# Attention and mixture-of-experts block on one core: batch 0's chain first, batch 3's projections in batch 0's tail, batch 0's shift by a selection product

## The chip, the cores and the metric

The kernel runs on one core of a Trainium2 chip. The metric is the device time of one execution in microseconds (us); lower is better. TensorE (PE) does matrix products into PSUM, VectorE (DVE) and ScalarE (ACT) read PSUM and SBUF, GpSimd (POOL) reads and writes SBUF alone, and SyncE (SP), ACT and POOL issue the transfers, which 16 DMA engines carry.

## The reference

Input `x` is 4 batches of 256 rows of 256 channels, and each batch has its own context of 64 channels, of which the first 256 rows are used by the causal mask.

```python
x = x + xattn(layernorm(x), ctx, Wq, Wkv, Wout)   # 16 heads of 16, causal softmax(q k / 4) v
x = x + ffn(layernorm(x), ...)                    # 16 experts of 176, top 4, 128 slots each,
                                                  # and a shared expert of 352
```

## The kernel before

Every engine runs a program written by hand; nothing reorders it. Semaphores tie the engines, and TensorE's order stands in `pe_order()`.

For each batch b there are these steps. `k`, `x`, `q`, `v` are TensorE's steps on the projections: keys, turning the normalised rows `xn`, queries, values. Queries and keys are float32 in PSUM; ACT and DVE (`split`, on POOL too for batches 1 to 3, `last_parts`) write each as three bfloat16 parts, SP stores the parts to memory (`store_parts`, 384 KB) and loads them back as rows (`load_rows`): 96 rows of 8 KB for the keys and 96 for the queries, in the combination of parts whose products add up to float32 scores. A row is one channel of one head group in one partition. Three row buffers hold batches 0 to 2; batch 3 reuses buffer 0.

The 12 steps `("s", b, u)` (L1207, L1210) make scores of which DVE takes the row maxima (L820). `shift_parts` splits the negative maxima into three parts on DVE, `("shift", b)` turns them on TensorE (L1221), ACT copies them to `shift_t` and sends them by DMA into three more partitions of `q_rows` (L626, `send_shift`), where the keys have ones. The steps `("st", b, g, u)` (L1237, L1242) then make the transposed scores, shift included, in a product over 99 partitions; ACT takes exponentials, POOL masks (`causal`), and `("o", b, g)` multiplies by the values. In `pe_order()` each `("st", b, ...)` is followed by an `("s", b + 1, ...)`. After the last group comes the batch's tail: `shift` of the next batch, `ot`, `at`, `wo`, with work from `TAIL_FILL[b]` between them. Of batch 0 that table was empty; batch 3's projections stood between the `s` steps of batch 0 and after `("shift", 0)`.

`KEEP_BUSY` puts products of ones (L1134) ahead of a step; they are issued in any case and wait for nothing of their own. The lines of SP's queue after the rows of batch 2 load the output and shared-expert weights (1.07 MB), then batch 3's rows, then the weights of the first expert group (four times 352 KB and 176 KB). POOL sets constants at the start; among them are `memset` of `v_ones` (L468) and of 32 partitions of `k_rows` (L470).

Of the kernel before, what the change touches and what calls it, by code (L numbers as in the profile page):

```python
# [12 lines left out]
P = 128  # L13
# [6 lines left out]
GH = 4  # L20
# [17 lines left out]
Q_PARTS = ((0,), (0,), (0, 1), (1, 2))  # L38
K_PARTS = ((0, 1, 2), (0, 1), (0,))
# [16 lines left out]
    ((), (), (), (), ()),  # L56
# [9 lines left out]
KEEP_BUSY = {("k", 0): 11, ("q", 0): 3, ("x", 1): 2, ("s", 0, 0): 8, ("shift", 0): 7}  # L66
# [12 lines left out]
def pe_order():  # L79
# [3 lines left out]
    def proj(b):  # L83
        steps.extend([("k", b), ("x", b), ("q", b), ("v", b)])

    for b in range(ROW_BUFS):
        proj(b)
    for u in range(3 * NG):
        steps.append(("s", 0, u))
        if u in (1, 4, 7):  # L90
            steps.append(({1: "x", 4: "k", 7: "v"}[u], 3))
    steps.extend([("shift", 0), ("q", 3)])
# [82 lines left out]
def build(nc, x, ctx_t, wq_t, wkv_t, wo_t, gate_t, w_gu, w_dn, sw_gu, sw_dn, out):  # L175
# [7 lines left out]
    with ExitStack() as ctx:  # L183
# [3 lines left out]
        def sem(name):  # L187
            return ctx.enter_context(nc.semaphore(name))
# [6 lines left out]
        mask_b = sb("mask_b", [P, P], BF16)  # L195
        slot_iota = sb("slot_iota", [P, CAP, NT], BF16)
# [120 lines left out]
        shift_in = [sem(f"shift_in{i}") for i in range(2)]  # L317
# [21 lines left out]
        def rows_of(eng, k, b):  # L339
            d, rows, runs = (k_parts_d, k_rows, K_PARTS) if k == "k" else (q_parts_d, q_rows, Q_PARTS)  # L340
            eng.wait_ge(stored[k][b], 16)
            src = d[b].rearrange("a (d h) x -> (a d) (h x)", d=HD)
            row = 0
            for run in runs:
                n = HD * len(run)
                eng.dma_start(rows[row:row + n, b % ROW_BUFS].rearrange("r h t -> r (h t)"),
                              src[HD * run[0]:HD * run[0] + n]).then_inc(rows_in[k][b], 16)
                row += n
# [5 lines left out]
        def _(sp):  # L354
            sp.dma_start(xs[:, 0:QT, :], x[0].rearrange("(t p) c -> p t c", p=P)).then_inc(x_in[0], 16)
            sp.dma_start(lat[:, 0, :], ctx_t[0, :, 0:S]).then_inc(lat_in, 16)
            sp.dma_start(wkv[:], wkv_t).then_inc(wkv_in, 16)
# [11 lines left out]

            def load_rows(b):  # L370
                if b >= ROW_BUFS:

                    t_ring.wait(sp, ("st", b - ROW_BUFS, NG - 1, 2))
                rows_of(sp, "k", b)
                if b >= 1:
                    rows_of(sp, "q", b)
# [33 lines left out]

            store_parts(3)
            load_rows(3)
            for e in group(0):
                load_gate_up(e)
                load_down(e)
            store_normalised(0)
            t_ring.wait(sp, ("st", 1, NG - 1, 2))
            for e in group(1):
                load_down(e)
            store_normalised(1)  # L420
            t_ring.wait(sp, ("st", 2, NG - 1, 2))
            for e in group(1):
                load_gate_up(e)
# [20 lines left out]
        def _(pool):  # L444
# [9 lines left out]
            def constant(ins):  # L454
# [13 lines left out]
            link(nc.gpsimd.memset(v_ones[:, :, :, :, HD:], 1.0))  # L468

            constant(nc.gpsimd.memset(k_rows[SPLIT_ROWS:P].rearrange("r b h t -> r (b h t)").bitcast(F32),  # L470
                                      1.0 + 0x3F80 / 2 ** 23))
            constant(nc.gpsimd.memset(zero_rows[:], 0.0))
# [26 lines left out]
            last_parts(2)  # L499

# [22 lines left out]
            for b in range(B):  # L523
                if b == 0:
                    last_parts(3)
                if b == 1:

                    pool.dma_start(xn2_d[T:T + CAP], zero_rows[:]).then_inc(zeros_stored, 16)
# [43 lines left out]
        def _(act):  # L572
# [44 lines left out]
            def send_shift(b):  # L617
                m_ring.wait(act, ("shift", b))
                if b >= 2:
                    act.wait_ge(shift_in[b % 2], 16 * (b // 2))  # L620
# [5 lines left out]
                act.dma_start(q_rows[SPLIT_ROWS:ROWS, b % ROW_BUFS],  # L626
                              shift_t[:, b % 2, :]).then_inc(shift_in[b % 2], 16)
# [54 lines left out]

            act.wait_ge(consts, 1)
# [6 lines left out]
            std_of(1)  # L690
            copy_v(0)
            copy_k(1)
            copy_x(1)
            std_of(2)
            std_of(3)
            copy_q(1)
            rows_of(act, "q", 0)
            copy_v(1)
            copy_k(2)
            copy_x(2)  # L700
            copy_q(2)
            copy_v(2)
            copy_x(3)
            copy_k(3)
            copy_v(3)
            send_shift(0)
            load_table(ACT.Exp)
            copy_q(3)
# [45 lines left out]
        def _(dve):  # L754
# [162 lines left out]
            def choose(batches, n):  # L917
# [13 lines left out]
                dve.wait_ge(consts, 7)  # L931
# [108 lines left out]
            normalise(1)  # L1040
            stats_of(2)
            stats_of(3)
            split(1, 0, "k")
            split(1, 1, "q")
            normalise(2)
            split(2, 0, "k")
            split(2, 1, "q")
            normalise(3)
# [3 lines left out]
            split(3, 0, "k")  # L1052
            split(3, 1, "q")
# [78 lines left out]
        def _(pe):  # L1132
# [93 lines left out]
            def scores_t(b, g, u):  # L1226

                job = ("st", b, g, u)
                if g == 0 and u == 0:
                    pe.wait_ge(shift_in[b % 2], 16 * (b // 2 + 1))  # L1230
                t_ring.begin(pe, job)
                bank = t_ring.bank(job)
                k, q = k_rows[0:ROWS, b % ROW_BUFS], q_rows[0:ROWS, b % ROW_BUFS]
                if u < 2:
                    for j in range(2):
                        h = GH * g + 2 * u + j
                        last = nc.tensor.matmul(bank[:, S * j:S * j + S], k[:, h, 0:P], q[:, h, :],  # L1237
                                                start=True, stop=True)
                else:
                    for j in range(GH):  # L1240
# [240 lines left out]
```

## Time and profile before

| | us |
|---|---|
| median of 3 runs | 244.89 (244.51 to 246.12) |
| profiled execution, own time | 244.86 |
| its span in the trace | 243.1 |
| TensorE busy | 191.7 (79%) |
| VectorE, GpSimd, ScalarE busy | 128.2, 89.9, 76.2 |

The span is what the trace covers; 1.8 us of the profiled execution lie around it. Times below are from the span's start. A busy TensorE may run at either of its clock levels, so its share says little of how much work it could still take; the chain of waits says what set the end.

### The profile page before, as it was taken

The page shows a single profiled execution, that of the slowest core. Times are in us where ns is not written, and L with a number is a line of the kernel's source. Part 1 is how long each engine was busy: PE and PEld are TensorE (multiplying, and loading weights), DVE is VectorE, ACT ScalarE, POOL GpSimd, SP SyncE. Part 2 cuts the span into 40 slices and gives each one's busy share as a digit, 9 for nine tenths or more (in the row PEclk, how much of TensorE's full clock was granted, in tenths as well). Part 3 has the DMA queues.
Part 4 walks back from the last instruction along what each step waited for, and adds up shares of the span by engine and source line. Part 5 has one row for each costly group of instructions (what it writes and reads, how often), then busy time and mean ns, then how long its engine had stood idle before and what let it go on. Part 6 is the DMA issues. An engine that isn't in the chain of part 4 may idle for free.

```text
span 243.1 us, 3730 instructions
## 1 busy us (share of the span) xinstructions
PE 191.7 (79%) x1311; PEld 136.6 (56%) x1311; DVE 128.2 (53%) x354; ACT 76.2 (31%) x165; POOL 89.9 (37%) x119
## 2 busy tenths in 40 slices
PE   8297699846986298999998789899999999997000
PEld 3165445424654265875686458677778887765000
DVE  3955645842752089459936563686745555323000
ACT  2132211132640057237515760252123332331000
POOL 7701337023560043105301520005135878877610
PEclk9887758995997569999999999999979999999555
DMA  5318997994069931300391101895121545544556
GB/s 175 105 65 197 241 220 206 175 273 150 3 131 246 372 112 43 126 0 3 96 319 35 43 0 46 287 266 175 45 85 47 78 76 87 84 67 50 62 72 119
DMA packets 17373, 30.26 MB, mean 124 GB/s; under 512 B 2188, under 2 KB 11692, under 8 KB 16588
## 3 DMA queue, kind: packets, MB, share of 16 engines
q1 hardware_dynamic: 13248, 22.47, 33.6%
q0 software_dynamic: 3744, 6.69, 15.1%
q10 hardware_dynamic: 364, 0.89, 1.7%
q8 instruction: 10, 0.16, 0.3%
q14 instruction: 7, 0.06, 0.1%
HBM read 21.15 MB, written 9.83 MB: 127 GB/s over the span
## 4 chain that ended last, share of the span: by engine, by line
PE 42%; DVE 16%; DMA 16%; issue 11%; POOL 9%; ACT 2%; POOLq 0%; DVEq 0%; ACTq 0%
DMA q_rows<-shift_t 8%; PE s_ps L1335 6%; PE m_ps L1351 5%; DMA out<-y_rows,tok_i 5%; DVE top L820 4%; PE m_ps L1186 4%; PE s_ps L1210 4%; PE s_ps L1207 3%; PE o_ps L1255 3%; POOL out L554 3%; DVE xn L792 3%; POOL odd_d L554 3%; PE t_ps L1237 2%; PE m_ps L1293 2%; POOL k_parts L542 2%
## 5 line engine op out<-in xcount | busy, mean ns | idle before, releaser
L494 POOL TENSOR_SCALAR_AFFINE_SELECT probs<-probs 128x256 f32<-128x256 f32 (+1 forms) x48 | 23.3, 486 | 60.8 <-ACT probs L606 59.0
L820 DVE TENSOR_REDUCE top<-s_ps 128x2 f32<-128x512 f32 (+1 forms) x48 | 32.1, 686 | 18.6 <-PE s_ps L1210 18.2
L606 ACT ACTIVATE probs<-t_ps 128x512 f32<-128x512 f32 x48 | 27.7, 597 | 23.0 <-PE t_ps L1237 20.3
L1335 PE MATMUL s_ps<-xn_t,sgu 128*128 128x256 f32 (+1 forms) x96 | 23.5, 385 | 0.0
L1237 PE MATMUL t_ps<-q_rows,k_rows 99*128 99x256 bf16 x64 | 13.6, 307 | 10.5 <-DMA q_rows<-shift_t 10.2
L1210 PE MATMUL s_ps<-k_rows,q_rows 96*128 96x128 bf16 (+1 forms) x128 | 20.4, 270 | 0.0
L1207 PE MATMUL s_ps<-mask_b,ident_b 128*128 128x256 bf16 (+1 forms) x48 | 17.4, 362 | 2.7 <-DVE top L820 2.4
L1335 PEld LDWEIGHTS s_ps<-xn_t,sgu 128*128 128x128 f32 (+1 forms) x96 | 16.5, 181 | 3.4 <-issue 0.6
L1210 PEld LDWEIGHTS s_ps<-k_rows,q_rows 96*128 96x128 bf16 x128 | 13.1, 113 | 4.7 <-issue 2.7
L554 POOL DMA_INDIRECT out<-y_rows,tok_i x8 | 12.8, 1599 | 4.7 <-DMA out<-y_rows,tok_i 3.2
L542 POOL DMA_INDIRECT xn<-xn_d,tok_i x4 | 4.3, 1068 | 25.3 <-DVE tok_i L992 24.4
L1018 DVE TENSOR_TENSOR e_mid<-s_ps,e_act 128x176 f32<-128x176 f32 x16 | 5.5, 341 | 15.3 <-ACT e_act L647 14.2
L554 POOL DMA_INDIRECT odd_d<-y_rows,tok_i x8 | 12.6, 1574 | 2.5 <-issue 2.5
L1237 PEld LDWEIGHTS t_ps<-q_rows,k_rows 99*128 99x128 bf16 x64 | 5.5, 108 | 14.2 <-DMA q_rows<-shift_t 11.3
L1186 PE MATMUL m_ps<-xn_t,wq 128*128 128x256 f32 x32 | 11.4, 516 | 1.9 <-ACT xn_t L592 1.6
L1351 PE MATMUL m_ps<-sdn,s_mid 128*128 128x256 f32 (+1 forms) x48 | 12.0, 388 | 1.0 <-DVE attn L843 0.8
L647 ACT ACTIVATE e_act<-s_ps 128x176 f32<-128x176 f32 x16 | 5.1, 318 | 24.2 <-PE s_ps L1409 22.6
L1428 PE MATMUL m_ps<-k_rows,e_mid_t 88*128 88x256 f32 x48 | 12.2, 379 | 0.0
L647 ACT ACTIVATE s_act<-s_ps 128x256 f32<-128x256 f32 (+1 forms) x12 | 4.6, 383 | 23.6 <-PE s_ps L1335 23.6
L1377 PEld LDWEIGHTS m_ps<-tok_vals,onehot 128*128 128x128 bf16 x160 | 11.0, 165 | 1.6 <-issue 0.6
L483 POOL TENSOR_TENSOR k_parts<-rest,k_parts 128x512 bf16<-128x512 f32 x3 | 3.5, 1153 | 21.6 <-DVE k_parts L804 12.9
L1026 DVE TENSOR_SCALAR y_rows<-m_ps,slot_w 128x256 f32<-128x256 f32 x16 | 7.7, 482 | 7.0 <-DMA out<-y_rows,tok_i 2.2
(166 smaller groups left out, 384.3 us busy)
## 6 DMA issues: line engine op xcount, KB each, us to landing
k_rows<-in_w_dn SPq DMA_DIRECT2D x12, 176.0 KB
k_parts_d<-k_parts SPq DMA_DIRECT2D x4, 384.0 KB, 4.7
q_parts_d<-q_parts SPq DMA_DIRECT2D x4, 384.0 KB, 4.0
k_rows<-k_parts_d SPq DMA_DIRECT2D x4, 384.0 KB, 5.1
q_rows<-q_parts_d SPq DMA_DIRECT2D x6, 256.0 KB, 7.8
wgu_early<-in_w_gu SPq DMA_DIRECT2D x4, 352.0 KB
q_rows<-in_w_gu SPq DMA_DIRECT2D x4, 352.0 KB
v_ones<-in_w_gu SPq DMA_DIRECT2D x4, 352.0 KB
```

The costliest lines, as they stand in the source:

```text
L494: nc.gpsimd.affine_select(out=v, in_=v, compare_op=ALU.is_ge, fill=0.0, base=0, pattern=[[0, v.shape[1]], [1, P]], channel_multiplier=-1). ...
L554: nc.gpsimd.indirect_dma_start(out=(odd_d if e % 2 else out)[:, :], out_offset=bass.IndirectOffsetOnAxis(ap=tok_i[:, e:e + 1], axis=0), in ...
L606: t_ring.emptied(nc.scalar.activation(probs[:, g % 2, u, :], t_ring.bank(job)[:], ACT.Exp, scale=HD ** -0.5), job)
L820: s_ring.emptied(nc.vector.tensor_reduce(dst, src, AX.X, ALU.max), job)
L1186: last = nc.tensor.matmul(m_ring.bank(job)[:, S * m:S * m + S], wq[:, c, P * m:P * m + P], xn_t[:, S * c:S * c + S], start=(c == 0), stop= ...
L1207: nc.tensor.matmul(masked, ident_b[:], mask_b[:].unsqueeze(1).to_broadcast([P, len(heads), P]), start=True, stop=False, skip_group_check=True)
L1210: last = nc.tensor.matmul(bank[:, keys * j:keys * j + keys], q_rows[0:SPLIT_ROWS, b % ROW_BUFS, h, P * qt:P * qt + P], k_rows[0:SPLIT_ROWS ...
L1237: last = nc.tensor.matmul(bank[:, S * j:S * j + S], k[:, h, 0:P], q[:, h, :], start=True, stop=True)
L1335: last = nc.tensor.matmul(s_ring.bank(("gu", b, c))[0:size, S * half:S * half + S], sgu[:, hc, half, at:at + size], xn2_t[:, hc, S * b:S * ...
L1351: last = nc.tensor.matmul(m_ring.bank(("shared", b))[:, H * qt:H * qt + H], s_mid[0:size, c, P * qt:P * qt + P], sdn[0:size, c, :], start= ...
L1377: last = nc.tensor.matmul(m_ring.bank(job)[:, n * j:n * j + n], onehot[:, e % HOTS, :, t], tok_vals[:, t, e, lo:hi], start=(t == 0), stop= ...
L1428: last = nc.tensor.matmul(m_ring.bank(job)[:, 0:H], e_mid_t[:, e % 2, c, :], wdn[e // EG][:, e % EG, c, :], start=(c == 0), stop=(c == 1))
```

## The change

1. POOL: the memsets of `v_ones`, `zero_rows` and `k_rows` go behind `last_parts(2)`. A constant `sel_b` (48 x 16, ones where row modulo 16 equals the head) is made in their place.
2. SP loads the rows of the queries of batch 0 too (ACT did), ahead of the stores of batch 1. The four loads of a batch's query rows become three: part 0 three times in one DMA and part 1 twice in one DMA, by a source of step 0, then part 2. ACT's queue takes the first two small loads (`lat`, `wkv`).
3. TensorE: the projections come in another order, `v` of batch 2 goes into the `s` steps, and batch 3's `x`, `k`, `v`, `q` go into batch 0's tail; the splits on DVE, the copies on ACT and `last_parts(3)` on POOL go with them, and so do three POOL DMAs (zeroing 1.4 MB) that stand behind `last_parts(3)`.
4. Batch 0's shift isn't sent by DMA. Its transposed scores are a product over 96 partitions and, added in PSUM, a product of `shift_t` (48 partitions) with one column of `sel_b` taken 128 times.
5. SP: the first expert group's loads go ahead of batch 3's stores and rows; batch 3's rows and the later expert loads wait for the shift's DMA (`after_shift`).

```diff
-Q_PARTS = ((0,), (0,), (0, 1), (1, 2))
+Q_PARTS = ((0, 3, 0), (1, 2, 0), (2, 1, 0))
-    ((), (), (), (), ()),
+    ((("x", 3), ("k", 3)), (("v", 3),), (("q", 3),), (), ()),
-KEEP_BUSY = {("k", 0): 11, ("q", 0): 3, ("x", 1): 2, ("s", 0, 0): 8, ("shift", 0): 7}
+KEEP_BUSY = {("k", 0): 9, ("q", 0): 3, ("x", 1): 2, ("s", 0, 0): 12, ("shift", 0): 7}
...
+                for k, d, rows, runs in (("k", k_parts_d, k_rows, K_PARTS), ("q", q_parts_d, q_rows, Q_PARTS)):
+                    sp.wait_ge(stored[k][b], 16)
+                    src = d[b].rearrange("a (d h) x -> a d (h x)", d=HD)
+                    row = 0
+                    for first, n, step in runs:
+                        part = src[first:first + n] if step else src[first:first + 1].to_broadcast([n, HD, NH * S])
+                        sp.dma_start(rows[row:row + HD * n, b % ROW_BUFS].rearrange("r h t -> r (h t)"),
+                                     part).then_inc(rows_in[k][b], 16)
...
+                if b not in shift_sent:
+                    return
...
+                n = ROWS if sent else SPLIT_ROWS
...
+                    if not sent:
+                        last = nc.tensor.matmul(v, sel_b[:, h:h + 1].to_broadcast([3 * NH, P]),
+                                                shift_t[:, b % 2, query:query + width], start=False, stop=True)
```

SP's queue of batch 1, before (the rows of keys and of queries):

```order
L368 DMA q_parts_d<-q_parts 128x3x512 [waits low_ready]
L346 DMA k_rows<-k_parts_d 48x4096 [waits k_stored1]
L346 DMA k_rows<-k_parts_d 32x4096
L346 DMA k_rows<-k_parts_d 16x4096
L346 DMA q_rows<-q_parts_d 16x4096 [waits q_stored1]
L346 DMA q_rows<-q_parts_d 16x4096
L346 DMA q_rows<-q_parts_d 32x4096 x2
L368 DMA k_parts_d<-k_parts 128x3x512 [waits low_ready]
```

and the same place now:

```order
L355 DMA q_parts_d<-q_parts 128x3x512 [waits low_ready]
L375 DMA k_rows<-k_parts_d 48x4096 [waits k_stored1]
L375 DMA k_rows<-k_parts_d 32x4096
L375 DMA k_rows<-k_parts_d 16x4096
L375 DMA q_rows<-q_parts_d 48x1x4096 [waits q_stored1]
L375 DMA q_rows<-q_parts_d 32x1x4096
L375 DMA q_rows<-q_parts_d 16x4096
L355 DMA k_parts_d<-k_parts 128x3x512 [waits low_ready]
```

The key loads are the same; the query loads are three, and the sizes shown are those of the destination (the sources of the first two are 3x16x4096 and 2x16x4096 with step 0 over the copies).

TensorE at the start of batch 0's transposed scores, before:

```order
L1221 MATMUL m_ps<-ident_b,shift 48x128 x2
L1186 MATMUL m_ps<-xn_t,wq 128x256 x4
L1237 MATMUL t_ps<-q_rows,k_rows 128x256 x2
L1207 MATMUL s_ps<-mask_b,ident_b 128x512
L1210 MATMUL s_ps<-k_rows,q_rows 128x128 x4
L1237 MATMUL t_ps<-q_rows,k_rows 128x256 x2
```

and now:

```order
L1228 MATMUL m_ps<-ident_b,shift 48x128 x2
L1254 MATMUL t_ps<-q_rows,k_rows 128x256
L1257 MATMUL t_ps<-shift_t,sel_b 128x256
L1254 MATMUL t_ps<-q_rows,k_rows 128x256
L1257 MATMUL t_ps<-shift_t,sel_b 128x256
L1214 MATMUL s_ps<-mask_b,ident_b 128x512
L1217 MATMUL s_ps<-k_rows,q_rows 128x128 x4
```

Batch 3's query product has left this place, and each product of rows is followed by one with the selection.

## Rows read from the trace of the kernel before

**Rows 1.** The page, part 2: 40 slices of the span, tenths (clock, DMA).

```profile
PEclk9887758995997569999999999999979999999555
DMA  5318997994069931300391101895121545544556
```

**Rows 2.** The chain of waits in order of time: start, us, what.

```profile
5.28 5.51 DVE xn L792 x2
...
34.34 3.52 PE s_ps L1134 x8
...
49.80 6.88 DMA q_rows<-shift_t
...
57.33 0.43 PE s_ps L1207
...
71.75 11.51 DMA q_rows<-shift_t
```

**Rows 3.** Timeline of POOL and DVE, 5 to 20 us: start, us, instruction.

```profile
5.02 5.21 POOL L470 MEMSET k_rows<- 32x6144 f32 x1
...
5.28 5.50 DVE L792 TENSOR_SCALAR xn<-xs,mv,rstd 128x256 f32<-128x256 f32 x2
...
18.14 0.73 DVE L792 TENSOR_SCALAR xn<-xs,mv,rstd 128x256 f32<-128x256 f32 x2
```

**Rows 4.** Timeline of 10 to 38 us: batch 0's queries, to its first scores.

```profile
10.84 1.12 PE L1175 MATMUL m_ps<-ident,xn 128*128 128x128 f32 x4 [4.74 <-DVE xn L792]
...
15.52 0.60 ACT L598 ACTIVATE q_parts<-m_ps 128x512 bf16<-128x512 f32 x1 [2.93 <-PE m_ps L1186]
...
18.05 0.37 SPq L368 DMA_DIRECT2D q_parts_d<-q_parts  x1
...
27.18 0.63 PE L1175 MATMUL m_ps<-ident,xn 128*128 128x128 f32 x4 [1.29 <-DVE xn L792]
...
37.66 0.57 PE L1207 MATMUL s_ps<-mask_b,ident_b 128*128 128x512 bf16 x1
```

**Rows 5.** DMA view, issues of 18.4 to 21 us: last figure us to landing.

```profile
q_parts_d<-q_parts SPq DMA_DIRECT2D x1, 384.0 KB, 2.9
k_rows<-k_parts_d SPq DMA_DIRECT2D x1, 384.0 KB, 5.5
k_rows<-k_parts_d SPq DMA_DIRECT2D x1, 128.0 KB, 6.1
```

**Rows 6.** DMA view, 102.30 to 102.75 us: packets, MB, share of 16 engines (shift alone).

```profile
q10 hardware_dynamic: 47, 0.02, 18.5%
```

**Rows 7.** DMA view, 25.35 to 25.80 us (first query rows, ACT's queue).

```profile
q10 hardware_dynamic: 18, 0.12, 67.0%
```

**Rows 8.** DMA view, 26.0 to 29.6 us (the other query rows of batch 0).

```profile
q10 hardware_dynamic: 121, 0.60, 94.4%
```

**Rows 9.** Timeline of TensorE, one group of batch 0's transposed scores at full clock.

```profile
64.03 0.39 PE L1237 MATMUL t_ps<-q_rows,k_rows 99*128 99x256 bf16 x2
64.26 0.27 PE L1207 MATMUL s_ps<-mask_b,ident_b 128*128 128x256 bf16 x1
...
65.14 0.39 PE L1242 MATMUL t_ps<-q_rows,k_rows 99*128 99x128 bf16 x4
65.54 0.28 PE L1207 MATMUL s_ps<-mask_b,ident_b 128*128 128x256 bf16 x1
```

**Rows 10.** Stretches: us, then busy us of PE, PEld, DVE, ACT, POOL; PEclk, DMA.

```profile
83.30:88.40 5.10, 5.10 (x31) 3.62 (x32) 2.74 (x5) 2.39 (x4) 1.44 (x3) 0.50 0.78 234
...
108.25:122.40 14.15, 13.37 (x152) 8.73 (x151) 12.34 (x35) 8.54 (x16) 5.80 (x12) 1.00 0.22 64
```

**Rows 11.** Timeline of 43 to 79 us: values and tail products, batch 0's last steps.

```profile
43.87 1.13 PE L1161 MATMUL m_ps<-wkv,lat 64*128 64x256 f32 x4
...
70.95 0.29 PE L1221 MATMUL m_ps<-ident_b,shift 128*48 128x128 bf16 x2
...
74.96 3.19 PE L1293 MATMUL m_ps<-wo,attn_t 128*128 128x256 f32 x8 [0.69 <-ACT attn_t L633]
```

More of the change, by code:

```diff
@@ L81, in pe_order @@
     steps = []
[L83 to L87, printed above, removed]
+    steps.extend([("k", 0), ("x", 0), ("q", 0), ("k", 1), ("v", 0), ("x", 1), ("q", 1), ("v", 1),
+                  ("k", 2), ("x", 2), ("q", 2)])
     for u in range(3 * NG):
         steps.append(("s", 0, u))
-        if u in (1, 4, 7):
-            steps.append(({1: "x", 4: "k", 7: "v"}[u], 3))
-    steps.extend([("shift", 0), ("q", 3)])
+        if u == 4:
+            steps.append(("v", 2))
+    steps.append(("shift", 0))
     for b in range(B):
@@ L316, in build @@
         rows_in = {k: [sem(f"{k}_rows_in{b}") for b in range(B)] for k in "kq"}
-        shift_in = [sem(f"shift_in{i}") for i in range(2)]
+        shift_in = [sem(f"shift_in{b}") for b in range(B)]
         shift_ready = sem("shift_ready")
@@ L337, in build @@
         GU_JOBS = list(GU)
[L339 to L348, printed above, removed]
+        shift_sent = range(1, B)
         block = ctx.enter_context(nc.Block())
@@ L368, in store_parts, with after_shift @@
                     sp.dma_start(d[b].rearrange("a p x -> p a x"), parts[k][:, b % 2]).then_inc(stored[k][b], 16)
+            def after_shift(b):
+                if b in shift_sent:
+                    sp.wait_ge(shift_in[b], 16)
+                else:
+                    m_ring.wait_emptied(sp, ("shift", b))
             def load_rows(b):
@@ L467, in _ @@
             constant(nc.gpsimd.tensor_copy(mask_b[:], cst[:]))
[L468 to L472, printed above, removed]
+            c16 = cst[0:3 * NH, 0:NH]
+            link(nc.gpsimd.memset(c16, 0.0))
+            for a in range(3):
+                link(nc.gpsimd.affine_select(out=c16, in_=c16, compare_op=ALU.not_equal, fill=1.0, base=-NH * a,
+                                             pattern=[[-1, NH]], channel_multiplier=1))
+            constant(nc.gpsimd.tensor_copy(sel_b[:], c16))
             def last_parts(b):
@@ L499, in _ @@
             last_parts(2)
+            link(nc.gpsimd.memset(v_ones[:, :, :, :, HD:], 1.0))
+            constant(nc.gpsimd.memset(zero_rows[:], 0.0))
+            constant(nc.gpsimd.memset(k_rows[SPLIT_ROWS:P].rearrange("r b h t -> r (b h t)").bitcast(F32),
+                                      1.0 + 0x3F80 / 2 ** 23))
             link(nc.gpsimd.memset(cst[:], 1.0))
@@ L702, in _ @@
             copy_v(2)
[L703 to L705 removed]
+            load_table(ACT.Exp)
             send_shift(0)
[L707 to L708 removed]
             filling = {"x": copy_x, "k": copy_k, "q": copy_q, "v": copy_v, "x2": copy_x2, "gu": gu_act}
```

69 lines of the change are left out of this document (37 added, 32 removed).

## The prediction

> **What bounds the kernel now.** I read the page's slices first, then the chain, then the stretches in which the chain waits for something other than TensorE. The slices show a TensorE clock that dips in the first half and again at the end, and DMA engines at 9 tenths from the third to the tenth slice and around the thirteenth [rows 1]. The chain names what held the first 83 us: 5.51 us of DVE on two normalisations, 3.52 us of idle products ahead of the first scores, and two waits for the 24 KB transfer of a shift, 6.88 us before batch 0's transposed scores and 11.51 us before batch 1's [rows 2], which begin at 83.30 (the stretch of [rows 10] starts there). Behind 83.30 the chain is products and DVE work, then routing and the experts, whose order is unchanged; so I follow the change up to that point (call it S1, the start of batch 1's transposed scores) and carry the difference to the end. The profiled execution took 244.86 us, 0.03 under the median of 244.89, with 1.8 us around its span; its own time is the base.
>
> **POOL's memsets.** The two normalisations of batch 0 took 5.50 us while POOL's memset of `k_rows` ran from 5.02 to 10.23; batch 1's, with POOL idle, took 0.73 [rows 3]. With the memset behind `last_parts(2)` they end at about 6.0 instead of 10.8: 4.77 us, on the path, since batch 0's queries wait for them. In their new place (an estimated 26 to 33 us) the memsets lie beside DVE's row maxima, which read PSUM; DVE's small shift operations come later, beside POOL's short constants, and I add 0.4 us. Price if the memset still met one of them: up to 4.8 us.
>
> **Batch 0's queries and first scores.** From the turning of `xn` to ACT's copy of the queries took 10.84 to 15.52, 4.7 us, and from there to the store 2.5 us, to 18.05 [rows 4]. The turning took 1.12 us there and 0.63 in batch 2 [rows 4]: TensorE had idled 4.7 us and no longer does, so I take 3.8 for 4.7. The store is then at 6.0 + 3.8 + 2.5 = 12.3, 5.7 earlier. The first scores began at 37.66 [rows 4] because TensorE came to them in order. Now: 4.8 less for the normalisation, about 2.0 less for `v` of batch 2, which goes behind them, about 1.3 less for the wait of batch 2's turning (1.29) [rows 4], which stands ahead of a split no more, and about 1.0 more for four more idle products (0.44 us each, 3.52 for eight [rows 2], or half of that if the clock has risen by then). That is 30 to 31 by TensorE; the clock may take off one or two. I take 30.
>
> **The query rows.** This is the dearest term, and the trace of before shows it only by analogy. The sources of the first two loads now have 3 and 2 as their outermost count, where they had 16 or 32. The one transfer of before with so small an outermost count is the shift's: 3 destination rows. In a stretch in which it ran alone its queue filled 18.5% of 16 engines [rows 6], that is 2.96 engines: it ran on three. A key load of 48 rows, beside it in the queue, has no such limit: it lands 5.5 us after its issue among two others and a store [rows 5]. So I expect the 48-row query load on 3 engines and the 32-row one on 2. Which ones the trace doesn't show; if a split starts from the same engine each time, two engines get 16 + 16 + 1 = 33 rows of 8 KB per batch; if the two loads lie apart, 17. I take 33, and the other end goes to the rivals.
>
> The Trainium skill ("DMA: Bandwidth & Descriptors", "Why a DMA increments its semaphore by 16 and not by 1") says that the slowest dimension that isn't 1, on both sides, decides how many engines a DMA uses, and that these are the lowest-numbered ones; its rules for kernel authors name a leading broadcast of step 0 as a way to lose engines. By it the count is 33; with 17 the sum would be that of the second rival. The trace agrees on the three engines, and no run so far shows which.
>
> A row's price: 18 packets of ACT's queue, 0.12 MB, took 67.0% of 16 engines over 0.45 us [rows 7], 4.8 us of engine time, 25 GB/s for one engine, or 0.33 us for 8 KB. With all rows in flight it was 0.60 MB in 94.4% of 16 engines over 3.6 us [rows 8], 11 GB/s, 0.74 us a row. Three engines at 25 GB/s ask for 75 GB/s, far under the 167 GB/s (0.60 MB in 3.6 us) that the queue moved in that stretch [rows 8], so I take 0.33, nearer the free end; 33 rows are 10.9 us, and 24.4 at the dear end.
>
> So: batch 0's queries are stored at 12.3 + 2.9 = 15.2 [rows 5]; its key rows, issued from about 12.7, keep the engines until about 18 to 19 (6.1 us for the third load [rows 5]); the query rows end at about 29, no later than TensorE's 30. Batch 1's stores, issued at about 16 and 20 on the same queue, wait on the loaded engines behind these rows, 1.2 us each (half of 2.9 is transfer), so SP, which waits for them before it issues the next rows, issues the keys at 30.5 (5.5 us, to 36) and the queries at 32, whose 33 rows run until 47 or, with keys that pass faster, 45. I take 46. Batch 2's come likewise at about 65, before S1.
>
> **From the scores to S1.** Batch 0's scores to its transposed scores took 37.66 to 56.7, of which 6.88 was the shift's transfer, now gone, and about 0.7 DVE's waits behind batch 3's products: 11.5 remain, and 30 + 11.5 = 41.5. The first product goes, then batch 1's first scores, at 57.33 before [rows 2], wait for its rows: 46, a gain of 11.3 us. The wait idles TensorE, so the next units start at the low clock (0.50, the 1.2 GHz level), as they did behind the wait at 83.30 [rows 10].
>
> From there to the product of the next shift (57.33 to 70.95) [rows 2, 11] is 13.6 us. The selection adds 32 products: a pair of 256 columns took 64.03 to 64.26, four of 128 columns 65.14 to 65.54 less a short wait [rows 9], so 2 x 0.23 + 0.36 = 0.82 a group, 3.3 for four groups, 3.4 with a few at the low clock; bounds 0 (all in waits for DVE) and 5 (low clock throughout, and no weight load hidden). Batch 3's `x` and `k` ahead of the last `o` add 0.63 + 1.13 [rows 4, 11], of which some 0.6 fall in a wait for POOL: 1.2. So the shift's product is at 46 + 13.6 + 3.4 + 1.2 = 64.2. The tail took from 70.95 to 78.15 [rows 11], 7.2 us, with 2.0 us of waits and 3.19 us of `wo` at the low clock; `v` (1.13) and `q` (about 2) fill the waits and keep the clock, so `wo` takes about 1.7: 7.2 + 3.1 - 1.5 - 1.0 = 7.8, to 72.0. The shift's transfer is sent at about 65 beside the weights that SP issued from 50 on, whose share on the loaded engines comes behind batch 2's query rows and lasts until about 73. In both rows of before the shift came only when earlier loads were through (6.88 and 11.51 us) [rows 2], so I put S1 at 73.
>
> The Trainium skill says in the same page ("Queues, rings and completion order") that an engine takes packets of its queues in turn. By that the shift would pass the weights and S1 be at 72, the sum 1 us lower; the 6.88 us of the row speak against it.
>
> S1 at 73 for 83.30 is 10.3 us. Batch 1's first units ran at 0.50 behind a gap of 5 us; batch 2's, which followed the tail at once, at 1.00, the 2.4 GHz level [rows 10]. The 5.1 us of low clock shrink to about 2.8, where DVE (2.74 busy) is next: 2.3. **Sum:** 244.86 - 10.3 - 2.3 = 232.3; I predict **232**.
>
> POOL's part of batch 3 and its three DMA issues (about 2.4 us) now stand before batch 1's masks; they end about 2 us into those steps, and the first `o` needs the masks 4.6 us in, so I count nothing; cover gone, 1 to 2 us. Batch 3's rows would land at about 90, for a use at about 95; the experts' loads have tens of us to spare.
>
> **The rivals.** First, the forecast, 227 to 241 (rows at 0.31 to 0.45 us, 4.6 us for each 0.07; selection 0 to 5). Second, the broadcast loads spread, or lie on different engines: batch 1's rows come at about 38 and don't bind, the transposed scores run from 41.5, S1 is at 42.1 + 13.6 + 3.4 + 1.2 - 2 + 7.8 = 66, the time 225 (219 to 227). For it: nothing in the trace shows a broadcast source from memory; against it: the three engines of [rows 6]. Third, slower: rows at 0.74 us. Batch 0's query rows end at 42.5, batch 1's at about 73, S1 at about 73 + 18.2 + 7.8 = 99, the time 258; it decides from the point where two times 33 rows cost 12 us more than taken, 0.51 us a row. For it: the dear rows [rows 8]; against it: so few engines ask for so little. Fourth, the change does what it says but the wait only moves: batch 3's rows, late on the same two engines, hold batch 2's stage by 8 us or more, 240 to 246.
>
> **Chances.** Forecast 0.68, second 0.14, third 0.10, fourth 0.08. The range, 220 to 242, takes in the forecast, nearly all of the second and a part of the fourth. A change of 1% (2.4 us) is about what a measurement of this kernel can tell from none (its runs spread by 0.7%). Faster by more needs a time under 242.4: 0.84; within 1%: 0.06; slower: 0.10.
>
> **What the profile of the changed kernel would show.** Batch 0's normalisations at 0.73 us; q stores at about 12; ranges of 10 us in which only two or three DMA engines work (a DMA share of 0.12 to 0.2) and the query loads landing 11 to 13 us after issue; TensorE waiting for `q_rows` of batch 1 at about 42 to 46; no wait of 5 us for a shift; the first units of batch 1's stage at full clock. I am wrong if the query loads land in 6 us (second rival) or take over 17 (third), or if batch 2's stage waits for batch 3's rows.

## The result, and the profile after

The changed kernel takes 260.09 us (median of 10 runs, 257.82 to 262.61) where the kernel before took 244.53 beside it: a ratio of 1.0635, 95% interval [1.0579, 1.0691]. It is slower by 6.4%; the forecast was 232, faster by 5%. Executions of one kernel can differ by some per cent: medians and ranges here take in all timed ones, ratios only those within 1.5% of the fastest. The profiled execution of the changed kernel took 255.6 us (span 253.9), less than each of the ten timed ones; all rows of it below are of that execution. Compared with the profiled execution of before, 244.86, it lost 10.7 us, and the rows account for that number; no trace shows the further 4.5 us up to the median.

The page's slices of the changed kernel (TensorE's granted clock and the DMA share, in tenths), against [rows 1]:

```profile
PEclk9979955955555569999999999999999999999655
DMA  6495166149475016921311930389321555554556
```

The clock is at half level from the ninth slice to the fourteenth; before, ahead of the last three slices, a 5 stood only in single ones. In the DMA row the fifth and the eighth slice have a 1, where before the engines were busy.

The timeline of VectorE (start, us, instruction), then of TensorE, against [rows 3, 4]:

```profile
5.39 0.73 DVE L801 TENSOR_SCALAR xn<-xs,mv,rstd 128x256 f32<-128x256 f32 x2
```

```profile
32.30 0.59 PE L1214 MATMUL s_ps<-mask_b,ident_b 128*128 128x512 bf16 x1 [5.69 <-DMA q_rows<-q_parts_d]
```

The first normalisation is as short as forecast, and the first scores come 5.4 us earlier than before; but TensorE stood ready 5.69 us before its rows did. The chain of waits of the changed kernel names those rows, and what stood in line with them:

```profile
12.58 3.12 DMA q_parts_d<-q_parts
...
17.77 15.39 DMA k_parts_d<-k_parts
...
36.92 15.91 DMA q_rows<-q_parts_d
...
112.12 8.12 DMA q_rows<-shift_t
```

Batch 0's query store at 12.58 is right to 0.3 us. Batch 1's key store, 384 KB, takes 15.39 us to land behind batch 0's query rows (2.9 in [rows 5] for a store of that size), and batch 1's query rows then take 15.91. The view of waits says the same by engine (total, times, longest), SyncE's and TensorE's rows:

```profile
SPq L375 <- DMA k_parts_d<-k_parts: 26.8, 2, 15.5
```

```profile
PE s_ps L1214 <- DMA q_rows<-q_parts_d: 10.7, 2, 5.7
```

In the stretches in which TensorE waits for them, the DMA share (next to last figure) is that of three engines of 16 (0.18 x 16 = 2.9), and with 70 GB/s (last figure) each moves 24 GB/s, 0.34 us for a row of 8 KB:

```profile
25.00:30.00 5.00, 1.61 (x8) 0.52 (x6) 0.80 (x2) 0.00 (x0) 3.97 (x4) 1.00 0.18 70
45.00:50.00 5.00, 2.48 (x12) 0.91 (x10) 0.80 (x5) 0.97 (x2) 0.41 (x1) 0.98 0.17 65
```

Then comes what the forecast didn't have. Batch 0's stage runs from batch 1's first scores, which had waited until 52.96, to the product of the next shift, 86.78: 33.8 us, where before it took 13.6 (57.33 to 70.95) [rows 2, 11]. The stretches of the changed kernel (busy us of PE, PEld, DVE, ACT, POOL; then PEclk and DMA) over that stage, its first 5 us, and the two around the point where the clock rises:

```profile
52.96:86.78 33.82, 33.82 (x177) 14.93 (x177) 9.73 (x17) 8.91 (x16) 5.38 (x11) 0.50 0.62 152
```

```profile
53.00:58.00 5.00, 5.00 (x23) 2.30 (x24) 1.38 (x2) 0.79 (x2) 0.41 (x1) 0.50 0.64 141
...
88.00:93.00 5.00, 5.00 (x16) 3.82 (x16) 1.36 (x4) 0.60 (x1) 0.47 (x1) 0.50 0.25 84
93.00:98.00 5.00, 4.26 (x28) 3.30 (x27) 2.09 (x4) 1.77 (x4) 2.29 (x3) 1.00 0.05 18
```

TensorE is busy 33.82 of 33.82 us and waits for nobody: it is itself slow. The clock is granted at 0.50, the 1.2 GHz level, for all of the stage and 6 us more. The timeline shows how the products stand in it, first three at the start of batch 0's transposed scores, while the clock was still high, then three of the middle:

```profile
47.02 0.28 PE L1254 MATMUL t_ps<-q_rows,k_rows 96*128 96x256 bf16 x1 [0.47 <-ACT shift_t L631]
47.24 0.28 PE L1257 MATMUL t_ps<-shift_t,sel_b 48*128 48x256 bf16 x1
47.45 0.28 PE L1254 MATMUL t_ps<-q_rows,k_rows 96*128 96x256 bf16 x1
...
61.05 0.39 PE L1257 MATMUL t_ps<-shift_t,sel_b 48*128 48x256 bf16 x1
61.37 0.40 PE L1254 MATMUL t_ps<-q_rows,k_rows 96*128 96x256 bf16 x1
61.70 0.39 PE L1257 MATMUL t_ps<-shift_t,sel_b 48*128 48x256 bf16 x1
```

Starts lie 0.22 us apart at the high clock and 0.33 at the low one. In [rows 9] two products of 256 columns took 0.23 together at the high clock. So where a product of 48 partitions stands beside one of 96, each start comes about twice as late after the last as in the pairs of [rows 9]. Behind S1 (96.82 here) the rest takes 157.1 us to the end of the span, against 159.8 before.

### The profile page after: what moved, and what is told of

It reads as the page before. It is cut to its first block, busy times and chain, and to the rows that moved or that the text cites. A ratio compares the mean times of both kernels' runs of the same rounds, so it can differ in the third digit from the quotient of the medians.

```text
span 253.9 us, 3804 instructions
## 1 busy us (share of the span) xinstructions
PE 208.1 (82%) x1345; PEld 139.9 (55%) x1345; DVE 122.6 (48%) x354; ACT 76.5 (30%) x165; POOL 90.8 (36%) x124
## 4 chain that ended last, share of the span: by engine, by line
PE 39%; DMA 25%; DVE 11%; issue 9%; POOL 9%; SPq 2%; ACT 1%; POOLq 0%; ACTq 0%; DVEq 0%
DMA q_rows<-q_parts_d 6%; DMA k_parts_d<-k_parts 6%; DMA out<-y_rows,tok_i 5%; PE m_ps L1366 4%; PE t_ps L1254 4%; PE s_ps L1350 4%; PE o_ps L1270 4%; DMA q_rows<-shift_t 3%; PE t_ps L1257 3%; POOL out L561 3%; DVE top L829 3%; PE s_ps L1217 3%; POOL odd_d L561 2%; PE s_ps L1214 2%; PE m_ps L1308 2%
## 5 line engine op out<-in xcount | busy, mean ns | idle before, releaser
L1214 PE MATMUL s_ps<-mask_b,ident_b 128*128 128x256 bf16 (+1 forms) x48 | 18.7, 390 | 12.7 <-DMA q_rows<-q_parts_d 10.7
L1254 PE MATMUL t_ps<-q_rows,k_rows 99*128 99x256 bf16 (+3 forms) x128 | 24.4, 271 | 2.4 <-ACT probs L613 1.1
L1217 PE MATMUL s_ps<-k_rows,q_rows 96*128 96x128 bf16 (+1 forms) x128 | 24.4, 306 | 0.0
L1254 PEld LDWEIGHTS t_ps<-q_rows,k_rows 99*128 99x128 bf16 (+1 forms) x128 | 10.8, 103 | 10.2 <-issue 3.5
L1214 PEld LDWEIGHTS s_ps<-mask_b,ident_b 128*128 128x128 bf16 x48 | 4.9, 102 | 20.9 <-issue 13.5
L1217 PEld LDWEIGHTS s_ps<-k_rows,q_rows 96*128 96x128 bf16 x128 | 13.8, 118 | 4.5 <-issue 2.2
L1193 PE MATMUL m_ps<-xn_t,wq 128*128 128x256 f32 x32 | 10.3, 480 | 2.0 <-ACT xn_t L599 2.0
L1270 PE MATMUL o_ps<-probs,v_ones 128*32 128x256 f32 x128 | 12.0, 451 | 0.0
L1027 DVE TENSOR_TENSOR e_mid<-s_ps,e_act 128x176 f32<-128x176 f32 x16 | 5.4, 341 | 13.5 <-ACT e_act L659 12.4
```

The costliest lines, as they stand in the source:

```text
L1214: nc.tensor.matmul(masked, ident_b[:], mask_b[:].unsqueeze(1).to_broadcast([P, len(heads), P]), start=True, stop=False, skip_group_check=True)
L1217: last = nc.tensor.matmul(bank[:, keys * j:keys * j + keys], q_rows[0:SPLIT_ROWS, b % ROW_BUFS, h, P * qt:P * qt + P], k_rows[0:SPLIT_ROWS ...
L1254: last = nc.tensor.matmul(v, k[:, h, key:key + P], q[:, h, query:query + width], start=True, stop=sent)
L1270: nc.tensor.matmul(o_ps[32 * j:32 * j + 32, 0:S], v_ones[:, b, 0, GH * g + j, :], probs[:, g % 2, j // 2, S * (j % 2):S * (j % 2) + S], st ...
```

## The experiments

Twelve kernels ran. Each time stands beside runs of the kernel before on the same chip (244.53 to 244.66).

| kernel | us, median (runs) | ratio to before, interval |
|---|---|---|
| changed kernel | 260.09 (257.82 to 262.61) | 1.0635 [1.0579, 1.0691] |
| a1_four | 238.47 (233.46 to 245.06) | 0.9615 [0.9518, 0.9711] |
| a2_sel96 | 254.45 (252.26 to 258.15) | 1.042 [1.0336, 1.0504] |
| a3_both | 224.46 (223.32 to 225.46) | 0.9176 [0.9117, 0.9235] |
| a4_dma0 | 229.98 (228.32 to 231.97) | 0.9445 [0.9369, 0.9521] |
| b1_before_step0 | 253.52 (251.74 to 256.01) | 1.0339 [1.0263, 1.0416] |
| b2_grouped48 | 232.06 (221.45 to 238.75) | none given |
| b3_sel80 | 223.94 (222.48 to 224.60) | 0.9143 [0.9074, 0.9212] |
| b3_sel64 | 231.32 (230.94 to 239.98) | 0.9448 [0.937, 0.9526] |
| c1_before_memsets | 242.32 (238.45 to 244.35) | 0.984 [0.9787, 0.9892] |
| c2_proj3_early | 226.74 (225.72 to 228.79) | 0.9317 [0.9249, 0.9385] |
| c3_group0_late | 224.47 (217.88 to 228.51) | none given |
| c4_noguard | 222.33 (221.05 to 225.15) | 0.9077 [0.9007, 0.9148] |

### The two suspects, each undone alone and together

**a1_four**: the changed kernel with its query rows read by four loads, none of which reads a source twice.

```diff
-Q_PARTS = ((0, 3, 0), (1, 2, 0), (2, 1, 0))
+Q_PARTS = ((0, 1, 1), (0, 1, 1), (0, 2, 1), (1, 2, 1))
```

> The changed kernel with the query rows loaded by four DMAs without a step-0 source, as before the change; all else as changed. Theory (two separate costs): the query loads land in 5 to 8 us again, batch 0's first scores start near 30, batch 1's no longer wait for rows, but the stretch of batch 0's transposed scores still crawls at a granted clock of 0.50, because the selection products cause that; the time comes to 243 to 248. Rival A (the clock is low only because of the 5 us wait behind the rows): with the rows in time the clock rises within a few us and the selection costs about 3.4 us, the time comes to 223 to 229. Rival B (the loads are harmless): 257 to 262.

**a2_sel96**: the selection and the shift's columns padded with zeros from 48 to 96 partitions; the loads stay.

```diff
-        sel_b = sb("sel_b", [3 * NH, NH], BF16)
+        sel_b = sb("sel_b", [SPLIT_ROWS, NH], BF16)
...
-        shift_t = sb("shift_t", [3 * NH, 2, S], BF16)
+        shift_t = sb("shift_t", [SPLIT_ROWS, 2, S], BF16)
...
+            link(nc.gpsimd.memset(shift_t[:], 0.0))
...
-                        last = nc.tensor.matmul(v, sel_b[:, h:h + 1].to_broadcast([3 * NH, P]),
+                        last = nc.tensor.matmul(v, sel_b[:, h:h + 1].to_broadcast([SPLIT_ROWS, P]),
```

> The changed kernel with the selection product padded with zeros from 48 to 96 partitions, so that it spans as many partitions as the product ahead of it; the step-0 loads stay. Theory (weight loads are not hidden between products that span different numbers of partitions, and the clock stays low with them): pairs of 256 columns start 0.22 us apart at the low clock and not 0.33, the clock rises some 5 us into the stretch, the stretch shortens from 33.8 us to about 18, the time comes to 240 to 245. Rival C (the selection costs by its columns alone): nothing changes, 257 to 262.

**a3_both**: both edits.

> Both edits: four query loads and the selection on 96 partitions. Theory: the forecast without its two mis-sized terms, 222 to 229. Rival A the same; rival C: 243 to 248.

**a4_dma0**: a1_four with batch 0's shift sent by DMA, as before, and no selection product.

```diff
-        shift_sent = range(1, B)
+        shift_sent = range(B)
...
-                        if b == 1:
+                        if b == 0:
```

> The changed kernel with four query loads and without the selection: batch 0's shift goes by DMA again, as in the kernel before. Theory: no product of 48 partitions in the stretch, so the clock rises as in the kernel before; batch 0's stage waits 3 to 7 us for the shift's DMA and is otherwise short, the time comes to 228 to 234. Rival A: the same or 1 to 3 us more than the run with four loads and the selection; rival D (batch 3's projections in the tail cost the time): 240 or more.

With both edits the change does what it was taken to do: 224.46. Here are a3_both's products at the point shown above, and its stage:

```profile
41.80 0.28 PE L1255 MATMUL t_ps<-q_rows,k_rows 96*128 96x256 bf16 x1 [0.47 <-ACT shift_t L632]
41.91 0.27 PE L1258 MATMUL t_ps<-shift_t,sel_b 96*128 96x256 bf16 x1
42.02 0.27 PE L1255 MATMUL t_ps<-q_rows,k_rows 96*128 96x256 bf16 x1
```

```profile
42.24:56.61 14.37, 14.37 (x178) 10.65 (x175) 9.12 (x17) 9.51 (x17) 7.35 (x17) 1.00 1.02 245
```

The same products, with twice as many partitions in the selection, take 14.37 us instead of 33.82: starts are 0.11 us apart and the clock stays at 1.00.

a1_four fell between its theories' ranges and its runs spread over 11.6 us. In its profiled execution, which took 240.82 us, the rows come at once, but the stage is nearly as slow as in the changed kernel, so the clock stays low without the wait for rows too (against rival A):

```profile
41.25:73.41 32.16, 32.16 (x178) 14.28 (x177) 9.10 (x17) 9.51 (x17) 6.88 (x16) 0.53 0.57 147
```

a2_sel96 missed its range (240 to 245) by 9 us, although its stage shrank from 33.82 to 16.0 us (54.32 to 70.33). The two make the cleanest pair, since this stage too comes behind a wait for rows and runs at clock 0.50 at first; here are its first two stretches:

```profile
54.00:58.00 4.00, 3.68 (x25) 2.80 (x26) 1.38 (x2) 0.92 (x2) 0.41 (x1) 0.58 0.58 125
58.00:62.00 4.00, 4.00 (x53) 3.11 (x52) 2.77 (x4) 2.45 (x5) 2.08 (x4) 1.00 0.97 148
```

Padded products start 0.21 us apart while the clock is low (0.33 unpadded), and the clock is at 1.00 from 58 us on. Much of what the stage gained was lost again at two places in the timeline of TensorE:

```profile
79.11 3.35 PE L1309 MATMUL m_ps<-wo,attn_t 128*128 128x256 f32 x8 [3.50 <-issue]
...
110.69 0.61 PE L1255 MATMUL t_ps<-q_rows,k_rows 99*128 99x256 bf16 x2 [5.55 <-DMA q_rows<-shift_t]
```

The first wait has no name in the profile. `wo` was issued at 58.4, behind batch 2's query loads, and landed 20.6 us later, at 79.0; in a3_both it took 8.3 us. The second is the fourth rival's place: the shift of batch 2, sent at 97.59, lands only while batch 3's query rows are on their way (17.36 us from 95.53 in the chain), and the next product waits 1.72 us more for those rows. So neither repair shows its whole worth alone. By the ratios, of 244.5 us, the loads' repair gives 24.9 us and the selection's 5.3, both together 35.7.

a4_dma0 came out as expected, with the wait that the selection is there to remove:

```profile
48.26 0.58 PE L1254 MATMUL t_ps<-q_rows,k_rows 99*128 99x256 bf16 x2 [8.41 <-DMA q_rows<-shift_t]
```

By the ratios the selection as in a3_both is worth 6.6 us over it; as written, with 48 partitions (a1_four), it loses 4.2.

### The loads alone

**b1_before_step0**: the kernel before with only its query loads changed.

```diff
-Q_PARTS = ((0,), (0,), (0, 1), (1, 2))
+Q_PARTS = ((0, 0, 0), (1, 1), (2,))
...
+                if k == "q":
+                    part = d[b].rearrange("a (d h) x -> a d (h x)", d=HD)[run[0]:run[0] + 1]
+                    part = part.to_broadcast([len(run), HD, NH * S])
```

> The kernel before with one part of the change alone: its four query loads become the three of the change (the first query part read three times, the second twice, the third once). Theory L (a load whose source is read again is carried by 3 or 2 engines, at 0.40 us a row, so a batch's query rows take 33 rows x 0.40 = 13 us): batch 0's first scores at 40 to 42 us instead of 37.66, batch 0's shift rows (49.80 in before) land behind batch 2's query rows, and the time is 249 to 258. Rival C (before's order issues the rows so early that only batch 0's are waited for): 246 to 248.5. Rival N (the loads cost nothing here, and what they cost in the changed kernel comes from its order): 243.5 to 245.5.

253.52: theory L. These loads alone make the kernel before 3.4% slower, 8.3 us. The chain has batch 0's query rows at 17.99 us, and the first scores, at 37.66 in [rows 4], come at 43.73, later than the 40 to 42 expected. Batch 0's shift was not held up as expected: it took 4.75 us, for 6.88 before.

```profile
25.60 17.99 DMA q_rows<-q_parts_d
```

```profile
43.73 0.58 PE L1210 MATMUL s_ps<-mask_b,ident_b 128*128 128x512 bf16 x1 [5.38 <-DMA q_rows<-q_parts_d]
```

### What is dear in the selection

**b2_grouped48**: a1_four with each bank's score products first and its selection products behind them. In this order the kernel doesn't compute the block's result, so only its time is read.

```diff
                     last = nc.tensor.matmul(v, k[:, h, key:key + P], q[:, h, query:query + width],
...
-                    if not sent:
+                if not sent:
+                    for j, (h, key, query, width) in enumerate(units):
+                        v = bank[:, width * j:width * j + width]
                         last = nc.tensor.matmul(v, sel_b[:, h:h + 1].to_broadcast([3 * NH, P]),
...
```

> a1_four with the products of batch 0's stage in another order: in each bank first the 2 or 4 score products of 96 partitions, then the 2 or 4 selection products of 48, so that the partition count changes 24 times in the stage instead of 64. Theory S (the product after a change of the partition count waits for its weights, 0.12 us at the low clock, and the pauses keep the granted clock at 0.50): stage from 41.25 to 73.41 in a1_four shrinks to 15 to 24 us, the clock is at 1.00 for at least a part of it, time 225 to 233. Rival K (48 partitions themselves, in whatever order, keep the clock low): stage 29 to 33 us at 0.50, time 235 to 241.

**b3_sel80** and **b3_sel64**: a3_both with the padding ended at 80 and at 64 partitions.

```diff
+SEL = 80
...
-        sel_b = sb("sel_b", [SPLIT_ROWS, NH], BF16)
+        sel_b = sb("sel_b", [SEL, NH], BF16)
...
-        shift_t = sb("shift_t", [SPLIT_ROWS, 2, S], BF16)
+        shift_t = sb("shift_t", [SEL, 2, S], BF16)
...
```

> a3_both with its selection padded to 80 partitions instead of 96. Theory S1 (any difference of partition count between neighbouring products delays the weights): as a1_four, 256-column products 0.33 us apart at the low clock, stage 28 to 33 us, time 234 to 242. Rival H (only neighbours on the two sides of 64 partitions delay it; 80 and 96 don't): as a3_both, stage 14 to 16 us at clock 1.00, time 223 to 226.

> a3_both with its selection padded to 64 partitions instead of 96. Theories S1 (any difference) and H (the two sides of 64): as a1_four, stage 28 to 33 us, time 234 to 242. Rival M (48 is bad because it is no multiple of 32): as a3_both, 223 to 226.

The products of b3_sel80, then of b3_sel64:

```profile
40.98 0.28 PE L1256 MATMUL t_ps<-q_rows,k_rows 96*128 96x256 bf16 x1 [0.47 <-ACT shift_t L633]
41.09 0.28 PE L1259 MATMUL t_ps<-shift_t,sel_b 80*128 80x256 bf16 x1
41.21 0.27 PE L1256 MATMUL t_ps<-q_rows,k_rows 96*128 96x256 bf16 x1
```

```profile
41.20 0.28 PE L1259 MATMUL t_ps<-shift_t,sel_b 64*128 64x256 bf16 x1
41.41 0.28 PE L1256 MATMUL t_ps<-q_rows,k_rows 96*128 96x256 bf16 x1
```

And the stages, from batch 1's first score product to the product of the next shift, of b3_sel80, b3_sel64 and b2_grouped48:

```profile
41.43:55.92 14.49, 14.49 (x178) 10.72 (x175) 9.12 (x17) 9.52 (x17) 6.92 (x16) 1.00 1.03 238
```

```profile
41.83:62.47 20.64, 20.64 (x177) 11.25 (x176) 9.10 (x17) 9.51 (x17) 7.03 (x17) 1.00 0.94 233
```

```profile
39.30:55.96 16.66, 16.66 (x178) 9.51 (x177) 9.10 (x17) 9.51 (x17) 7.18 (x17) 1.00 1.04 251
```

80 beside 96 costs nothing (0.11 us apart); 64 beside 96 costs what 48 does (0.21). So neither any difference of partition count (S1) nor multiples of 32 (M) decides, but whether the two neighbours lie on different sides of 64 partitions (H), as far as these four counts beside 96 can tell. All three stages ran at clock 1.00, so they price the change of kind by itself: 20.64 less 14.49 is 6.15 us for 61 changes (one into and one out of each of the 30 selection products in this stretch, and one out of the last before it), 0.10 us each. b2_grouped48 has 23 such changes in its stretch; that gives 2.3 us, and its stage is 2.2 us longer than b3_sel80's. Its 16.66 us at clock 1.00 is theory S, and in this execution 48 partitions don't keep the clock low in whatever order (rival K); others of this kernel, up to 238.75 us, were not traced.

The Trainium skill ("TensorEngine Tiling (Array Packing)", "Tiling Modes") says that 64 rows are a mode of the array of their own and that changing the mode drains TensorE. The border and the fixed price agree, though no row of a trace names a mode.

What remains of the changed kernel's 33.82 us, 33.82 - 20.64 = 13.2, goes with the low clock. Some 1.6 us of it would come from a low start alone, which cost the padded selection that much (16.0 in a2_sel96, 14.37 in a3_both). b3_sel64 was expected at 234 to 242 with a stage of 28 to 33 us, and lies at 231.32; its profiled stage ran at 1.00 throughout, and one of its three timed runs took 239.98.

The traces narrow down what alternating kinds do to the clock. b3_sel64 and b2_grouped48 began the stage at 1.00 and kept it. The changed kernel began it at 0.50, and a1_four fell to 0.50 within a microsecond of its first transposed scores, as the spacing of its products shows:

```profile
40.41 0.28 PE L1257 MATMUL t_ps<-shift_t,sel_b 48*128 48x256 bf16 x1
40.62 0.37 PE L1254 MATMUL t_ps<-q_rows,k_rows 96*128 96x256 bf16 x1
40.92 0.39 PE L1257 MATMUL t_ps<-shift_t,sel_b 48*128 48x256 bf16 x1
```

Neither rose again while the selection lasted: its last product stands at 79.89 and 68.20, and the clock was back at 1.00 at 93.0 and 71.4. a2_sel96, padded, rose within 4 us of its first scores. So in these traces alternation keeps a low clock from rising; that it brings a high one down is not shown. Why the clock fell in a1_four, when TensorE's last pauses ahead of the stage (0.99 and 0.47 us) were those of b3_sel64 (1.00 and 0.47), and why it stayed low for 13 us behind the last selection product of the changed kernel, stays open.

### The other parts of the change

**c1_before_memsets**: the kernel before with GpSimd's three memsets moved behind `last_parts(2)`; TensorE's wait for them moves with them, from the first scores to the first transposed scores.

```diff
-            link(nc.gpsimd.memset(v_ones[:, :, :, :, HD:], 1.0))
-            constant(nc.gpsimd.memset(k_rows[SPLIT_ROWS:P].rearrange("r b h t -> r (b h t)").bitcast(F32),
-                                      1.0 + 0x3F80 / 2 ** 23))
-            constant(nc.gpsimd.memset(zero_rows[:], 0.0))
...
             last_parts(2)
+            link(nc.gpsimd.memset(v_ones[:, :, :, :, HD:], 1.0))
+            constant(nc.gpsimd.memset(k_rows[SPLIT_ROWS:P].rearrange("r b h t -> r (b h t)").bitcast(F32),
+                                      1.0 + 0x3F80 / 2 ** 23))
+            constant(nc.gpsimd.memset(zero_rows[:], 0.0))
```

> The kernel before with one part of the change alone: GpSimd's three memsets move behind its part of batch 1 and 2's splits. Theory G (the 4.77 us that VectorE loses at its first normalisation is on the path to the end, as the prediction counted it): normalisation 0.73 us, first scores at 33 to 34 instead of 37.66, time 239.0 to 241.5. Rival P (something else holds batch 0's rows or its transposed scores, 56.72, so that it is given back before batch 0's stage): first scores earlier, first transposed scores at 55 to 57, time 243 to 245.5. Rival M (the memsets, some 5 us of GpSimd, now stand beside the maxima on VectorE and slow them): 245.5 to 248.

The median is 242.32, between theory G and rival P, and the ratio, 0.984, stands for 240.7 us, within theory G; a change of under 2% doesn't decide between them. The trace has rival P's sign: the first scores come at 30.88, but the first transposed scores at 57.03, for 56.72 before. In between TensorE's order has batch 3's turning, and VectorE's normalisation for it has now met the moved memsets (timeline of the three engines):

```profile
29.45 8.32 DVE L791 TENSOR_SCALAR xn<-xs,mv,rstd 128x256 f32<-128x256 f32 x2
...
32.38 5.24 POOL L497 MEMSET k_rows<- 32x6144 f32 x1
...
37.92 0.88 PE L1174 MATMUL m_ps<-ident,xn 128*128 128x128 f32 x3 [5.99 <-DVE xn L791]
```

The stall moved to another normalisation. The changed kernel has the memset at 29.24, with its last normalisation over at about 24 and batch 3's turning in the tail, so no normalisation meets it there: the parts of the change need one another.

**c2_proj3_early**: a3_both with batch 3's projections back among batch 0's first scores.

```diff
-    ((("x", 3), ("k", 3)), (("v", 3),), (("q", 3),), (), ()),
+    ((), (), (), (), ()),
...
-        if u == 4:
-            steps.append(("v", 2))
-    steps.append(("shift", 0))
+        if u in (1, 3, 5, 7):
+            steps.append({1: ("v", 2), 3: ("x", 3), 5: ("k", 3), 7: ("v", 3)}[u])
+    steps.extend([("shift", 0), ("q", 3)])
...
```

> a3_both with batch 3's projections, normalised rows and splits back among batch 0's first scores and behind its shift, as in the kernel before, so that batch 0's tail has nothing to fill it. Theory F (they cost TensorE time ahead of batch 0's stage, and the tail idles without them): first transposed scores at 44 to 47 instead of 41.80, and the tail is no shorter, so 226 to 230. Rival N (TensorE waits for VectorE's maxima there anyway, so it makes no difference where they stand): 223 to 226.

226.74, in theory F's range but by another way: the stage began no later (first transposed scores at 40.27, not 44 to 47), and the tail without filling left TensorE idle ahead of the first product that needs the shift's rows (the profile names no releaser), with a low clock behind it (0.50 from 65 to 70):

```profile
64.87 0.58 PE L1261 MATMUL t_ps<-q_rows,k_rows 99*128 99x256 bf16 x2 [4.30 <-issue]
```

**c3_group0_late**: a3_both with the first group's expert weights loaded behind batch 3's rows.

```diff
-            for e in group(0):
-                load_gate_up(e)
-                load_down(e)
             store_parts(3)
             load_rows(3)
+            for e in group(0):
+                load_gate_up(e)
+                load_down(e)
```

> a3_both with the first group of expert weights loaded behind batch 3's rows instead of ahead of them, as in the kernel before. Theory N (batch 3's rows aren't needed before batch 2's stage, near 87, and the weights not before 130, so the order decides nothing): 223 to 226. Rival W (the weights then travel while a later batch's shift rows do, and a stage waits for those): 226 to 232, with a wait of PE for q_rows<-shift_t that a3_both hasn't.

**c4_noguard**: a3_both whose SyncE doesn't wait for shifts ahead of the bulk loads.

```diff
             def after_shift(b):
-                if b in shift_sent:
-                    sp.wait_ge(shift_in[b], 16)
-                else:
-                    m_ring.wait_emptied(sp, ("shift", b))
+                return
```

> a3_both without the waits that the change put ahead of the bulk loads (SyncE no longer waits for a batch's shift rows before it issues batch 3's rows and the expert weights). Theory B (bulk loads that are issued first hold up the few shift rows behind them, 6.88 and 11.51 us in before): the stages of batches 1 to 3 begin 2 to 6 us later each, time 228 to 240. Rival N (in this order the transfers no longer meet, or the tail covers them): 223 to 226.

c3_group0_late has the median of a3_both, 224.47, but its four runs lie between 217.88 and 228.51, so its time says little; its trace is for theory N, with batch 1's transposed scores at 64.61 (64.46 in a3_both) and no wait of TensorE for a shift by DMA (rival W). c4_noguard, 222.33, lies just under theory N's range and is no slower than a3_both: theory B is refuted. The 2.1 us by which it is faster aren't its edit's: in its profile the first scores stand at 27.13 against 29.86, ahead of the first wait left out, and from the first sent shift to the next it is 22.5 us, a3_both's 22.3.

What the other parts give isn't taken apart to the end: a4_dma0, without the selection, begins batch 1's transposed scores at 69.94, 13.4 us ahead of the kernel before, and no run divides this among the new order, the memsets and the loads.

## Why the prediction was wrong

By its own steps, the profiled times give this. Base 244.86, S1 (the start of batch 1's transposed scores) at 96.82 for 83.30 (forecast 73), and 157.1 us behind S1 for 159.8 (2.7 gained, forecast 2.3): 244.86 + 13.5 - 2.7 = 255.7. Of the 23.8 us by which S1 is off, 7.0 lie ahead of the stage, 15.6 in it and 1.2 in the tail.

- **Memsets, normalisations, query store: right** (0.73 us; 12.58 for 12.3). That the moved memset might meet another normalisation, which the text priced at up to 4.8 us, is what c1 shows in before's order, at 8.32 for 0.73. That the first normalisation's 4.77 us are on the path to S1 is not shown: in c1 they were lost again at another normalisation.
- **Query rows: mechanism and price of a row right, the wait ahead of them too short.** The loads lie on three engines, each batch's stores and loads queue behind those of the last, and batch 1's rows bind. A row took 0.34 us for the 0.33 taken. They bound at 52.96, not 46, for two reasons: SyncE issued the last of them at 36.92 rather than 32, since the key store behind the first batch's rows took 15.39 us and landed at 33.2; and they took 15.91 us where 14 were forecast. 33 rows at 0.34 us are 11.2 us; the other 4.7 fall where the DMA share was still 0.75 to 1.02 (37 to 41 us), with batch 1's key rows and batch 2's stores in flight. The dear end, 0.74, was not reached. The Trainium skill's rule that the prediction cited ("DMA: Bandwidth & Descriptors") is borne out by the share of 0.18 and by b1, where it was 0.13, two engines, from 40 to 43 us.
- **The selection's 3.4 us: the step that failed.** It priced a product of 48 partitions from a pair of 99 in [rows 9], as if the partition counts of neighbours didn't matter, and its upper bound of 5 let the low clock double only the selection's own products. Measured in its place: 6.15 us for the change of kind (b3_sel64 less b3_sel80) and 13.2 us that go with the low clock over the whole stage (the changed kernel less b3_sel64). Padding alone takes the stage from 33.82 to 16.0 us (a2_sel96). Without the change of kind the stage lies under the 13.6 + 3.4 + 1.2 = 18.2 forecast, also where it began at the low clock, so the price was then, if anything, too dear.
- **The clock behind the wait.** The text had the next units start at 0.50 after the wait for batch 1's rows, which they did, and took it that the stage would soon be at full clock; it was low for 40 us, with TensorE busy throughout. The tail took 10.0 us for 8.8, with the clock at 0.50 for its first 6 us; in a3_both, at 1.00, it took 7.9.
- **Rivals.** The third named a time near the result, 258, for a reason that did not come, rows at 0.74 us: that is luck. The second, with loads that don't bind, was put at 225 with S1 at 66; a3_both, which makes both suspects harmless, has S1 at 64.46 and 224.46. The fourth's wait is there in a2_sel96. Batch 2's shift took 8.12 us in the changed kernel too, behind batch 3's rows, but TensorE waited 0.63 us for it.
- **A misreading without effect.** The DMA row of before stands at 7 to 9 tenths from the fourth slice to the ninth [rows 1], not at 9 from the third to the tenth; no term of the sum uses it.

Two parts of the diff decide, then: as written they cost more than all the rest of the change wins, and without them a3_both is 8.2% faster than before.

## What to carry to other kernels

Before small products are slipped between larger ones, look whether their partition counts lie on the same side of 64; padding with zeros to the neighbours' count costs TensorE nothing and here saved 10.7 us by the ratios (a1_four against a3_both). A load whose source has 3 or 2 as its outermost count ran here on as many engines of 16 and held up the stores queued behind it; read the DMA share of the stretch, and split the load by rows instead. And when a repair seems to be worth little, look whether the next defect has taken its place: two that hide one another must be undone together.

## What the runs showed of the hardware

- Matrix products of 256 columns start 0.11 us apart at the 2.4 GHz level when both have more than 64 partitions (96 and 80, 96 and 96), and 0.21 to 0.22 apart when one has 96 and the other 64 or 48.
- The granted clock stayed at 0.50 for 40 us although TensorE's rows left no gap; with the same products padded it rose from 0.50 to 1.00 within 4 us of the first scores.
- Three DMA engines moved 24 GB/s each, and a store of 384 KB queued behind a load on them took 15.39 us to land, for 2.9 us before.
- A tensor operation of VectorE of 0.73 us (two instructions) took 8.32 beside GpSimd's memsets.
